# Adding routed expert outputs onto the residual with accumulating transfers instead of VectorE

### Which function is being tuned?

```python
x = x + attention(layernorm(x))               # with its own inner layernorm and residual
n = layernorm(x)
shared = (silu_and_mul(n @ shared_gate_up.T) @ shared_down.T) * sigmoid(n @ shared_gate.T)
probs = softmax(n @ gate.T)                   # 8 experts
weights, selected = top_k(probs, 2)
combined = zeros
for e in range(8):
    w_e = where(selected == e, weights, 0).sum(-1)
    combined += w_e[:, None] * (silu_and_mul(n @ w13[e].T) @ w2[e].T)
out = x + shared + combined
```

### Which lines change?

- A routed row in `row_tab` gets its routing weight as a further 32-bit word (row width 514 to 516 half-precision elements). VectorE writes the weight into `y16` where it wrote `wts` before. The table is declared as 32-bit integers, and its transfers are issued on 32-bit views.
- The copy of an expert block from PSUM to `eo` becomes a multiplication by the row's weight, read from the loaded row. `exp_tab` then holds weighted parts.
- SyncE's loads into `cx` and VectorE's `combine` are gone. GpSimd's queue issues 32 transfers from `exp_tab` onto `acc` that add in flight: for four pairs the first part, then for the same four pairs the second part, each of which waits until the first part of its pair has landed.
- `acc` is laid out so that a partition holds two neighbouring tokens (2 KB in one piece in DRAM) in place of two tokens 128 apart. The load of `acc`, the adds and the store to `out` follow this.
- The store of a pair waits for the landing of its second add.

```diff
--- before.py
+++ after.py
@@ -32,7 +32,7 @@
 FE = 176
 FH = FE // 2
 ROWS = T + P
-RW = 2 * D + 2
+RW = 2 * D + 4
 SPARE = 2 * NE
 NBLK = (2 * T + NE * (P - 1)) // P + 1
 RING = 8
@@ -51,9 +51,9 @@
     ds = bass.ds
 
 
-    row_tab = nc.dram_tensor("row_tab", ((NE * ROWS + (SPARE - NE) * P), RW), f16, kind="Internal").ap()
+    row_tab = nc.dram_tensor("row_tab", ((NE * ROWS + (SPARE - NE) * P), RW // 2), i32, kind="Internal").ap()
     exp_tab = nc.dram_tensor("exp_tab", (2 * T + SPARE * P, D), f32, kind="Internal").ap()
-    pad_tab = nc.dram_tensor("pad_tab", (NE * P, RW), f16, kind="Internal").ap()
+    pad_tab = nc.dram_tensor("pad_tab", (NE * P, RW // 2), i32, kind="Internal").ap()
     xs_tab = nc.dram_tensor("xs_tab", (T, D), f32, kind="Internal").ap()
 
 
@@ -105,7 +105,6 @@
     upper = place("upper", [P, P], bf16)
     ones = place("ones", [P, P], bf16)
     idtab = place("idtab", [P, NP, 2, 2], i32)
-    wts = place("wts", [P, NP, 2, 2], f32)
     w8 = place("w8", [P, 2, NE], f32)
     eoff = place("eoff", [P, 2, NE], f32)
     gam = place("gam", [P, 2, KD], f32)
@@ -177,8 +176,6 @@
     tb = later("tb", [1, NBLK, NE], f32, base_ffn + 24576)
     tbb = later("tbb", [1, NBLK, NE - 1], f32, base_ffn + 24576)
     tw = later("tw", [1, 3, NBLK], f32, base_ffn + 24576)
-    at = [base_ffn]
-    cx = later("cx", [P, PARTS, 2, 2, D], f32, base_ffn + 24576)
     acc = place("acc", [P, NP, 2, D], f32, at=base_wG)
 
     scores = nc.alloc_psum_tensor("scores", [P, 2 * 512], f32)
@@ -326,7 +323,7 @@
 
                 sp.wait_ge(sem("pads_built"), n + 1)
                 sp.dma_start((pad_tab, row_tab[NE * ROWS:, :])[n].rearrange("(n p) w -> p n w", p=P),
-                             pads[n][:, :, :]).then_inc(sem("pads_stored"), 16)
+                             pads[n][:, :, :].bitcast(i32)).then_inc(sem("pads_stored"), 16)
 
             for n in range(3):
                 load_chunk(n)
@@ -378,7 +375,7 @@
 
                 r = sp.value_load(tab_r[0:1, ds(n, 1)], min_val=0, max_val=NE * ROWS + (SPARE - NE - 1) * P)
                 wait(sp, f"scattered{u}", (n - u) * 2)
-                sp.dma_start(rows[:, u, :], row_tab[ds(r, P), :]).then_inc(sem(f"rows_loaded{u}"), 16)
+                sp.dma_start(rows[:, u, :].bitcast(i32), row_tab[ds(r, P), :]).then_inc(sem(f"rows_loaded{u}"), 16)
 
             sp.wait_ge(sem("vlo_done"), NP + 1)
             for u in range(RING):
@@ -393,26 +390,10 @@
                 for t in (-2, -1):
                     pair = sp.snap(i * 2 + t)
                     row = first_row(pair)
-                    sp.dma_start(acc[:, ds(pair, 1), :, :].rearrange("p a t d -> p (a t) d"),
-                                 xs_tab[ds(row, 2 * P), :].rearrange("(t p) d -> p t d", p=P)
+                    sp.dma_start(acc[:, ds(pair, 1), :, :].rearrange("p a t d -> p (a t d)"),
+                                 xs_tab[ds(row, 2 * P), :].rearrange("(p t) d -> p (t d)", p=P)
                                  ).then_inc(sem("acc_loaded"), 16)
 
-            for u in range(RING):
-                sp.wait_ge(sem(f"scattered{u}"), 16 * (NBLK // RING))
-
-            def load_parts(pair, u):
-                rows_ = [first_row(pair), first_row(pair + T // (2 * P))]
-                wait(sp, "combined", pair - PARTS + 1)
-                for k in range(2):
-                    sp.dma_start(cx[:, u, k, :, :],
-                                 exp_tab[ds(rows_[k], 2 * P), :].rearrange("(t p) d -> p t d", p=P)
-                                 ).then_inc(sem(f"parts_loaded{u}"), 16)
-
-            for u in range(PARTS):
-                load_parts(u, u)
-            with sp.Fori(1, NP // PARTS) as i:
-                for u in range(PARTS):
-                    load_parts(i * PARTS + u, u)
             sp.wait_ge(sem("out_stored"), 16 * NP)
 
 
@@ -956,16 +937,16 @@
                 step(n, n % RING)
 
 
-            def store_out(pair):
+            def store_out(pair, u, i):
                 row = act.snap(pair * 2 * P)
-                act.wait_ge(sem("combined"), pair + 1)
-                act.dma_start(out[ds(row, 2 * P), :].rearrange("(t p) d -> p t d", p=P),
-                              acc[:, ds(pair, 1), :, :].rearrange("p a t d -> p (a t) d")
+                act.wait_ge(sem(f"both_added{u}"), i * 16 + 16)
+                act.dma_start(out[ds(row, 2 * P), :].rearrange("(p t) d -> p (t d)", p=P),
+                              acc[:, ds(pair, 1), :, :].rearrange("p a t d -> p (a t d)")
                               ).then_inc(sem("out_stored"), 16)
 
             with act.Fori(0, NP // PARTS) as i:
                 for u in range(PARTS):
-                    store_out(i * PARTS + u)
+                    store_out(i * PARTS + u, u, i)
 
 
         @block.vector
@@ -1137,7 +1118,8 @@
                     elif i == 2:
                         ins = tt(pr[:, :, :], ex[:, :, :], bc(small[:, 2, :], NE), ALU.mult)
                     elif i == 14:
-                        dve.tensor_copy(wts[:, ds(p, 1), :, :].rearrange("p a k t -> p (a k) t"), vtmp[:, :, :])
+                        weights = y16[:, par, :, :, :].bitcast(f32)[:, :, :, D + 1]
+                        dve.tensor_copy(weights, vtmp[:, :, :])
                         ts(sg[:, par, :], tg[:, :], 1.0, 0.5, ALU.add, ALU.mult)
                         tt(mk[:, :, :], one[:, 0, :, :], one[:, 1, :, :], ALU.add)
                         ins = dve.tensor_copy(cum[:, par, 0, :], cum[:, 1 - par, 2, :])
@@ -1430,7 +1412,8 @@
                         wait(dve, f"scattered{r}", ((n - 2) // RING) * 16)
                     else:
                         dve.wait_ge(sem(f"scattered{r}"), (n - 2 - r) * 2)
-                    dve.tensor_copy(eo[:, r, :], banks[6 + r % 2][:, 0:D]).then_inc(sem("eo_done"), 1)
+                    ts(eo[:, r, :], banks[6 + r % 2][:, 0:D], rows[:, r, :].bitcast(f32)[:, D + 1:D + 2], None, ALU.mult
+                       ).then_inc(sem("eo_done"), 1)
 
             dve.wait_ge(sem("xs_done"), 2 * NP)
 
@@ -1443,24 +1426,6 @@
                 step(n, n % RING)
 
 
-            def combine(pair, u, i):
-
-                dve.wait_ge(sem(f"parts_loaded{u}"), i * 32 + 32)
-                for k in range(2):
-                    for t in range(2):
-                        row = acc[:, ds(pair, 1), t, :].rearrange("p a d -> p (a d)")
-                        w = wts[:, ds(pair, 1), k, t:t + 1].rearrange("p a t -> p (a t)")
-                        ins = stt(row, cx[:, u, k, t, :], w, row, ALU.mult, ALU.add)
-                    ins.then_inc(sem("combine_half" if k == 0 else "combined"), 1)
-                    if k == 0:
-                        dve.wait_ge(sem("combine_half"), pair + 1)
-
-            dve.wait_ge(sem("acc_loaded"), 16 * NP)
-            with dve.Fori(0, NP // PARTS) as i:
-                for u in range(PARTS):
-                    combine(i * PARTS + u, u, i)
-
-
         @block.gpsimd
         def _(pool):
             def x_pow(b, j, k):
@@ -1523,7 +1488,7 @@
                     for t in range(2):
                         pool.indirect_dma_start(
                             out=row_tab, out_offset=bass.IndirectOffsetOnAxis(ap=di[:, par, k, t:t + 1], axis=0),
-                            in_=y16[:, par, k, t, :], in_offset=None
+                            in_=y16[:, par, k, t, :].bitcast(i32), in_offset=None
                         ).then_inc(sem(f"rows_stored{par}"), 16)
 
             def w2_turn(first, end):
@@ -1620,6 +1585,21 @@
             for u in range(RING):
                 pool.wait_ge(sem(f"scattered{u}"), 16 * (NBLK // RING))
 
+            def add_part(pair, u, k, i):
+
+                if k == 1:
+                    pool.wait_ge(sem(f"first_added{u}"), i * 16 + 16)
+                row = pool.snap((pair + k * NP) * 2 * P)
+                pool.dma_start(acc[:, ds(pair, 1), :, :].rearrange("p a t d -> p (a t d)"),
+                               exp_tab[ds(row, 2 * P), :].rearrange("(p t) d -> p (t d)", p=P), accum_op=ALU.add
+                               ).then_inc(sem(f"first_added{u}" if k == 0 else f"both_added{u}"), 16)
+
+            pool.wait_ge(sem("acc_loaded"), 16 * NP)
+            with pool.Fori(0, NP // PARTS) as i:
+                for k in range(2):
+                    for u in range(PARTS):
+                        add_part(i * PARTS + u, u, k, i)
+
 
 # ---- launch: one core; inputs and outputs as the reference has them ----
 def kernel(**inputs):
```

### What does the profiler show before the change?

How to read it: one execution, slowest core, us unless ns; L and a number is a source line. 1 busy time by engine, 2 the same in 40 slices (tenths; PEclk the granted TensorE clock), 3 DMA queues, 4 the chain that set the end, 5 groups by cost and what they waited for, 6 DMA issues and landing times.

```text
span 743.7 us, 16475 instructions
## 1 busy us (share of the span) xinstructions
PE 610.6 (82%) x4605; PEld 570.7 (77%) x4606; DVE 502.6 (68%) x1705; ACT 293.3 (39%) x696; POOL 309.3 (42%) x435
## 2 busy tenths in 40 slices
PE   4778989889999889999989999659888789888500
PEld 3677979888998888998888999658777778877400
DVE  5668778688767788767688768574555445545377
ACT  3344554443543443543444544314344334334200
POOL 7124443454443454443454443652444344434400
PEclk9789999999999999999899999868999999999855
DMA  7502030110110110110110120233334443334399
GB/s 219 154 29 88 30 110 1 58 57 2 58 58 1 57 57 0 57 57 1 57 57 0 57 81 2 82 100 107 112 103 126 123 131 116 115 94 128 114 335 320
DMA packets 52457, 64.29 MB, mean 86 GB/s; under 512 B 5881, under 2 KB 47417, under 8 KB 52281
## 3 DMA queue, kind: packets, MB, share of 16 engines
q1 hardware_dynamic: 41528, 41.69, 19.2%
q0 software_dynamic: 6528, 17.87, 6.5%
q10 hardware_dynamic: 4352, 4.20, 1.6%
HBM read 35.38 MB, written 29.41 MB: 87 GB/s over the span
## 4 chain that ended last, share of the span: by engine, by line
PE 26%; issue 25%; DVE 20%; POOL 12%; DMA 9%; ACT 3%; SPq 3%; DVEq 1%; POOLq 0%; ACTq 0%
PE bank L223 10%; PE probsT L223 9%; POOL row_tab L1524 5%; DMA exp_tab<-eo,rows 3%; DMA rows<-row_tab 3%; POOL hT L1510 3%; DMA cx<-exp_tab 2%; POOL xT L1488 2%; PE scores L664 2%; PE scores L223 1%; DVE h L1198 1%; DVE acc L1453 1%; DVE x L1059 1%; DVE qT L1017 1%; PE bank L683 1%
## 5 line engine op out<-in xcount | busy, mean ns | idle before, releaser
L223 PE MATMUL bank<-yT,wG 128*128 128x256 f32 x1056 | 137.6, 287 | 0.3 <-DVE h L1198 0.2
L223 PEld LDWEIGHTS bank<-yT,wG 128*128 128x128 f32 x1056 | 130.4, 192 | 1.0 <-DVE h L1198 1.0
L1510 POOL TENSOR_TENSOR hT<-h,hT 128x256 fp32r<-128x256 f32 x80 | 59.6, 746 | 113.8 <-ACT hT L832 113.7
L223 PE MATMUL probsT<-wE,rT 128*128 x432 | 88.8, 344 | 20.6 <-issue 20.6
L223 PE MATMUL probsT<-wS,hT 128*128 128x256 f32 (+1 forms) x576 | 90.3, 312 | 16.0 <-DVE dd L1168 11.2
L223 PEld LDWEIGHTS probsT<-wS,hT 128*128 128x128 f32 (+1 forms) x576 | 80.0, 210 | 23.4 <-issue 15.1
L223 PEld LDWEIGHTS probsT<-wE,rT 128*128 128x128 f32 x432 | 74.2, 203 | 22.5 <-issue 22.5
L1610 POOL DMA_INDIRECT exp_tab<-eo,rows x72 | 70.9, 985 | 31.9 <-issue 28.8
L1411 DVE SCALAR_TENSOR_TENSOR eth<-eth,probsT 128x176 f32<-128x176 f32 x72 | 24.3, 338 | 79.1 <-ACT eth L937 73.6
L1524 POOL DMA_INDIRECT row_tab<-y,di x64 | 65.0, 1015 | 18.3 <-issue 18.1
L223 PE MATMUL bank<-w2s,ehT 88*128 x432 | 71.7, 303 | 0.0
(11 more groups left out here) (164 smaller groups left out, 1142.7 us busy)
## 6 DMA issues: line engine op xcount, KB each, us to landing
rows<-row_tab SPq DMA_DIRECT2D x72, 128.5 KB, 2.1
cx<-exp_tab SPq DMA_DIRECT2D x32, 256.0 KB, 4.9
x_in<-x SPq DMA_DIRECT2D x18, 256.0 KB, 3.3
xs_tab<-x SPq DMA_DIRECT2D x16, 256.0 KB, 2.7
acc<-xs_tab SPq DMA_DIRECT2D x16, 256.0 KB
out<-acc ACTq DMA_DIRECT2D x16, 256.0 KB, 5.4
stage<-w SPq DMA_DIRECT2D x8, 352.0 KB, 3.7
stage<-wgu SPq DMA_DIRECT2D x4, 352.0 KB, 5.9
```

Source lines behind the costliest of these rows:

```text
L223: ins = pe.matmul(dst, lhs(a), rhs(b), start=first and n == 0, stop=last and n == 2)
L1510: pool.tensor_tensor(hT[:, 1, u, :], h32[:, u % 2, :], hT[:, 0, u, :].bitcast(f32), ALU.subtract).then_inc(sem("hlo_done"), 1)
```

### How fast was the old version?

| | |
|---|---|
| median of 3 runs | 746.07 us |
| the runs | 746.25, 742.84, 746.07 us |
| span of the profiled execution | 743.7 us |
| mean granted TensorE clock | 0.917 |
| PE / DVE / ACT / POOL busy | 82% / 68% / 39% / 42% |
| HBM read / written | 35.38 MB / 29.41 MB |

### Faster or slower?

Change in run time: +2.7%.

| | before | after |
|---|---|---|
| median | 746.16 us (4 runs, 742.84 to 747.62) | 766.53 us (4 runs, 762.97 to 769.87) |
| ratio | | 1.0268, 95% interval 1.0213 to 1.0322 |
| profiled span | 743.7 us | 761.1 us |
| last scatter landed, in the trace | 703.96 us | 699.64 us |
| from there to the end | 39.74 us | 61.46 us |

The kernel became 2.7% slower, 20.4 us by the medians. In the traces the last stage, from the landing of the last scatter to the end, grew by 21.7 us. What lies ahead of it ended 4.3 us earlier in this one profiled execution: TensorE was busy there for 605.9 us against 610.6 us with the same number of matmuls, at a mean granted clock of 0.95 against 0.94 of full speed.

A forecast was written before the change was run, and what follows sets the result against it. The prediction took the DMA engines to bound the last stage (39.8 us); issue (40 to 53 us) and transport (62 to 65 us if doubled), with gaps from waits, gave a middle of about 57 us, 17 us more: 763 us, range 742 to 785 us.

The forecast's parts named there:

- Where the change acts: Last stage, 39.8 us behind the last scatter: bound by the DMA engines; removing VectorE's 27.9 us of work gains little.
- Transport: Adds in the last stage also read their destination; if that doubles the parts' engine time to 50 us, stage 62 to 65 us.
- Issue: GpSimd's queue, last stage: 32 adds at the scatters' price take 32 to 45 us; with start and last store 40 to 53 us.
- The middle of 57 us for the stage: Last stage with the adds: about 57 us, 17 us more than before, giving 763 us for the kernel.
- The waits of second parts for first ones: Adds in the last stage: each second part's wait for its first leaves further gaps in each group of four; no size given.
- What was to cost nothing: Routed rows and expert blocks: 4 bytes more in 1,028 and multiplication in place of the copy cost nothing that shows.
- The strongest way to the other side: Last stage: plain-rate adds, faster 2 KB pieces, hidden issue; about 34 us, kernel 740 us; faster by over 0.5% given 0.12.

### Why was the prediction right, and what was off in it?

**The main cause.** The transfers that add in flight took about twice the DMA engine time of transfers that only move the same 8.39 MB: 47.2 against 22.8 us in two kernels whose code differs in nothing else (both unrolled, with all first parts ahead of all second ones), and the last stage, which the DMA engines bound, took 59.2 against 36.5 us. In the changed kernel itself the adds took 47.8 us where the loads had taken 24.8 us, the engines were 98% busy, and the stage grew from 39.7 to 61.5 us. That growth of 21.7 us accounts for the measured slowdown of 20.4 us (746.16 to 766.53 us).

**Where the change acts.** The prediction said that only the time behind the last scatter counts, and that the DMA engines, not VectorE, bound it, so that taking away 27.9 us of VectorE work would gain little. That held. With the adding transfers taken back and all else of the change kept, VectorE worked 24.2 us in the stage and the stage was 37.3 us; with plain copies onto `acc`, all first parts ahead and no VectorE work at all it was 36.5 us. One reading was too strong: VectorE didn't mostly wait for loads before, it was busy for 27.9 us of the stage and idle ahead of its instructions for 12.8 us, of which 9.5 us were waits for loads. The conclusion doesn't hang on it.

**Transport.** The prediction took as its dearer case that an add has to read its destination and so doubles the parts' engine time, to 50 us in a stage of 62 to 65 us. Measured were 47.8 and 61.5 us. It had no row for this price and put the doubling as an assumption, so that the size came out so near is in part luck. The Trainium skill, in the page DMA: Bandwidth & Descriptors, section Rules for kernel authors, says that an accumulating DMA reads its destination and writes it later; the doubling here agrees with an extra read, but no run separates the read from the addition, so why an add costs double is argued and not shown. Packet size alone isn't it: SyncE's plain loads in 2 KB packets (4608 of them) took 23.6 us, the adds in as many packets 47.8 us. Adds of half the size, in as many packets, took 28.7 us (one run), so a part of the price may hang on the packet; how much stays open.

**Issue: the term that was mis-sized.** The prediction priced GpSimd's issue by the scatters, 0.985 us with some 0.4 us ahead of it, 32 to 45 us for all 32, a floor of 40 to 53 us for the stage. An add occupied GpSimd 0.87 us and a plain copy 0.54 us, and unrolled, with all first parts ahead, the 32 were issued in 28.7 and 17.0 us. The stage of 36.5 us with those plain copies lies below that floor. The middle of 57 us for the stage, and so 763 us for the kernel, lay between the top of this floor and the transport case, and neither of the two gives it; measured were 61.5 and 766.5 us. Issue hid almost wholly behind transport, which alone would have given 62 us and about 768 us. The weight given to issue is what pulled the middle 3.5 us too low.

**The waits of second parts for first ones.** The prediction counted them as gaps on top. Putting all first parts ahead and unrolling the loop, which also takes away GpSimd's gaps between issues, gained only 2.3 us with adds (61.5 to 59.2 us), though GpSimd had idled 19.6 us in waits: the adds already issued kept the engines full. With copies the same edit gained 12.9 us (49.4 to 36.5 us); there GpSimd had waited 17.2 us and the engines were only 0.79 full, so the transfers already issued ran out while it waited. How the 12.9 us divide between the waits and the loop's gaps was not measured. The idle time in a row didn't say what a wait costs.

**What was to cost nothing.** The wider row and the multiplication on the way out of PSUM (0.471 against 0.409 us for each block) did cost nothing that shows: with only the adding transfers taken back the kernel took 739.21 us against 744.14 us before, ratio 0.989 (0.9816 to 0.9964). That it became faster, and not only as fast, the prediction didn't foresee; 2.4 us of it show in the last stage (37.3 against 39.7 us), and the cause of the rest is not shown.

**The strongest way to the other side** was adds at the plain rate, with issue hidden behind them, a stage of 34 us and 740 us in all. Issue did hide. It was the rate of the adds that kept it from happening: with plain copies and all first parts ahead the stage was 36.5 us and the kernel took 740.51 us.

### What carries over to other kernels?

For transfers like these, count an adding one at twice the engine time of a plain one until a trace says otherwise. In a stage that the DMA engines bound, like this one at 92%, load plainly and add on an engine that has time. Whether adding transfers pay where the DMA engines have room, no run here shows. Read a queue's bound from the DMA share, the rate and the queue's engine time together: 0.98 at 205 GB/s where the same bytes went at 317 GB/s before pointed to dearer transfers, and then settle it with a kernel that leaves out only the suspect operation, as the plain copies did here. Before counting a wait as a loss, see whether the engines behind it ran dry: taking the waits and the loop's gaps away gained 2.3 us under adds and 12.9 us under copies.

### What did the runs show of the hardware?

- An adding transfer of 256 KB from DRAM onto SBUF: 32 of them took 47.2 to 47.8 us of all 16 engines, against 22.8 us for GpSimd's plain copies without waits and 23.6 us for SyncE's plain loads.
- On GpSimd's queue the 32 plain copies showed 2560 packets and the 32 adds 4608 for the same access patterns; the instruction itself took 0.54 and 0.87 us. The adds are broken up finer. Adds of 128 KB showed 4608 packets too, and took 28.7 us for half of the bytes, in one run.
- Plain loads of parts in 2 KB packets took 23.6 us, in 1 KB packets 24.8 us, for 8.39 MB.
- The engine time of the same 32 copies was 28.0 us in groups of four, where the engines were 0.79 full, and 22.8 us unrolled with all first parts ahead, where they were 0.92 full. So a queue's share in the profile can be more than its transfers need.
